# GpSimd takes two of each quarter's eight token tiles at the end of the expert stages

## The diff under test

Of each quarter's eight token tiles, VectorE and ScalarE treat the first six. GpSimd treats the other two with four operations on 128x256 elements: first choice times weight (the weight broadcast along the features), second choice times weight, and two additions to X. It waits for the same transfers, and before the last quarter also for the shared expert's additions. In the last stage the stores wait for GpSimd's count as well.

```diff
-    stored, scaled = sem("stored"), sem("scaled")
+    stored, scaled, pool_step = sem("stored"), sem("scaled"), sem("pool_step")
+    OWN = 6
...
                     sp.wait_ge(w_step, W_STEPS + 2 * q + 2)
+                    sp.wait_ge(pool_step, 3 * q + 3)
...
+            ch = Chain(pool, pool_step, 0)
+            pool.wait_ge(w_step, W_STEPS)
+            for q in range(4):
+                own = slice(q * 8 + OWN, (q + 1) * 8)
+                first, second, part = xs[0][:, own, 0:D], xs[1][:, own, 0:D], X[:, PAD + q * 8 + OWN:PAD + (q + 1) * 8, :]
+                pool.wait_ge(returned[q], 32)
+                if q == 3:
+                    pool.wait_ge(sh_added, NBLK)
+                pool.tensor_tensor(first, first, W0[:, own].unsqueeze(2).to_broadcast([P, 8 - OWN, D]), ALU.mult)
+                ch(pool.tensor_tensor(second, second, W1_[:, own].unsqueeze(2).to_broadcast([P, 8 - OWN, D]), ALU.mult))
+                ch(pool.tensor_tensor(part, part, first, ALU.add))
+                ch(pool.tensor_tensor(part, part, second, ALU.add))
...
-                for t in range(q * 8, (q + 1) * 8):
+                for t in range(q * 8, q * 8 + OWN):
                     last = act.activation(xs[1][:, t, 0:D], xs[1][:, t, 0:D], ACT.Identity, scale=W1_[:, t:t + 1])
...
-                for t in range(q * 8, (q + 1) * 8):
+                for t in range(q * 8, q * 8 + OWN):
                     last = dve.scalar_tensor_tensor(X[:, PAD + t, :], xs[0][:, t, 0:D], W0[:, t:t + 1], X[:, PAD + t, :], ALU.mult, ALU.add)
                 ch(last)
                 dve.wait_ge(scaled, q + 1)
-                part = X[:, PAD + q * 8:PAD + (q + 1) * 8, :]
-                ch(dve.tensor_tensor(part, part, xs[1][:, q * 8:(q + 1) * 8, 0:D], ALU.add))
+                part = X[:, PAD + q * 8:PAD + q * 8 + OWN, :]
+                ch(dve.tensor_tensor(part, part, xs[1][:, q * 8:q * 8 + OWN, 0:D], ALU.add))
```

## The computation

```python
# gelu kind (used twice)
router_probs = softmax(x @ gate_w + gate_b)
expert_values, expert_indices = top_k(router_probs, k=2)
expert_values = expert_values / (sum(expert_values) + 1e-09)
h = gelu(einsum('bsd,edi->bsei', x, ew1) + eb1)
all_outputs = einsum('bsei,eid->bsed', h, ew2) + eb2
moe_out = einsum('bse,bsed->bsd', weights_E, all_outputs)
return x + _mlp(x, sh_w1, sh_b1, sh_w2, sh_b2) + moe_out
# swiglu kind (used twice, behind an attention of its own)
combine = sum(one_hot(topi, N_EXPERTS) * topw[..., None], axis=1)
shared = swiglu(h2, sh_gate, sh_up, sh_down)
eout = einsum('etf,efd->etd', silu(gate) * up, e_down)
spec = einsum('etd,te->td', eout, combine)
return X + (shared + spec)
```

## Where the time went without the edit

| what | value |
|---|---|
| time, median of 3 runs | 2548.61 us (2543.14 to 2552.37) |
| profiled execution: time, span | 2549.16 us, 2547.4 us |
| busy share: TensorE, VectorE, ScalarE, GpSimd | 87%, 68%, 63%, 47% |

### Its profile

One profiled execution on the slowest core, in us unless ns is written; L12 is line 12 of the kernel. 1 busy time (PEld: TensorE's weight loads), 2 busy tenths in 40 slices (PEclk: granted clock), 3 DMA queues, 4 the chain that ended last, 5 costly groups with the idle time before them and its releaser, 6 DMA issues. The chain is left out here.

```text
span 2547.4 us, 59995 instructions
## 1 busy us (share of the span) xinstructions
PE 2211.5 (87%) x18928; PEld 1617.6 (63%) x18928; DVE 1741.5 (68%) x5549; ACT 1592.9 (63%) x3564; POOL 1206.2 (47%) x1722
## 2 busy tenths in 40 slices
PE   8999997999698888997978888799688798888896
PEld 5666665899466565896855555588344455555685
DVE  7788785543777876444767777466787577776566
ACT  5666674576576664675668888333484288885343
POOL 4466664454235555453234665456301245664463
PEclk9999998999799998998979999799898899998998
DMA  8100002123100003223000000222300000002124
GB/s 289 55 8 14 13 12 82 50 72 91 30 2 12 15 18 101 56 71 98 0 6 2 16 16 17 81 71 72 83 1 1 5 2 8 17 16 69 53 75 134
DMA packets 134009, 116.58 MB, mean 46 GB/s; under 512 B 22919, under 2 KB 120213, under 8 KB 131664
## 3 DMA queue, kind: packets, MB, share of 16 engines
q1 hardware_dynamic: 116432, 78.17, 10.8%
q0 software_dynamic: 17280, 34.65, 4.1%
HBM read 58.22 MB, written 56.36 MB: 45 GB/s over the span
## 5 line engine op out<-in xcount | busy, mean ns | idle before, releaser
L1257 ACT ACTIVATE A_Pm<-A_t 128x768 f32<-128x768 f32 (+1 forms) x512 | 468.5, 915 | 131.3 <-PE A_t L1705 127.7
L371 POOL DMA_INDIRECT ybuf<-F_yo,F_idx x284 | 314.0, 1106 | 286.1 <-issue 141.1
L1455 DVE TENSOR_REDUCE A_padm<-A_s 128x4 f32<-128x1024 f32 x264 | 322.9, 1223 | 62.5 <-PE A_s L1697 60.6
L225 POOL DMA_INDIRECT xbuf<-xs,dst x256 | 269.7, 1054 | 104.0 <-issue 58.4
L1732 PE MATMUL A_ot<-A_Pm,A_V 128*32 128x256 f32 (+3 forms) x3640 | 296.8, 390 | 24.9 <-POOL A_Pm L1136 23.0
L741 PE MATMUL F_hb<-F_xT,F_wt 128*128 128x128 f32 x2272 | 307.1, 278 | 1.0 <-issue 0.6
L1705 PE MATMUL A_t<-A_Q,A_K 32*128 32x256 f32 (+1 forms) x2560 | 304.7, 332 | 0.0
L1136 POOL TENSOR_SCALAR_AFFINE_SELECT A_Pm<-A_Pm 128x512 f32<-128x512 f32 x256 | 165.0, 644 | 266.8 <-ACT A_Pm L1257 265.1
L741 PEld LDWEIGHTS F_hb<-F_xT,F_wt 128*128 128x128 f32 x2272 | 275.6, 191 | 10.9 <-issue 5.7
L753 PE MATMUL F_out<-F_WA,F_g 128*128 x1704 | 246.8, 281 | 27.0 <-DVE F_g L571 23.1
L1697 PE MATMUL A_s<-A_K,A_Q 32*128 32x256 f32 (+1 forms) x1584 | 202.3, 332 | 60.2 <-DVE A_padm L1455 46.2
(11 more groups left out here) (428 smaller groups left out, 5003.5 us busy)
## 6 DMA issues: line engine op xcount, KB each, us to landing
F_xr<-xbuf SPq DMA_DIRECT2D x284, 68.0 KB
xbuf<-A_zero SPq DMA_DIRECT2D x16, 1088.0 KB, 18.1
xs<-ybuf SPq DMA_DIRECT2D x32, 512.0 KB, 6.9
ybuf<-F_yo,F_idx POOLq DMA_INDIRECT x284
xbuf<-xs,dst POOLq DMA_INDIRECT x256
F_WA<-in_L_ffn_ew SPq DMA_DIRECT2D x2, 2048.0 KB
F_WA<-in_L_ffn_ew SPq DMA_DIRECT2D x16, 256.0 KB
F_WA<-in_L_ffn_e_gate SPq DMA_DIRECT2D x2, 1024.0 KB
```

The source lines that it names most:

```text
L225: pool.indirect_dma_start(out=G["XBUF"][:, :], out_offset=bass.IndirectOffsetOnAxis(ap=G["dst"][:, t, c:c + 1], axis=0), in_=G["xs"][c][:, ...
L371: pool.indirect_dma_start(out=YBUF[:, :], out_offset=bass.IndirectOffsetOnAxis(ap=idx[n][:, h:h + 1], axis=0), in_=yo[r][:, h, :], in_offs ...
L1257: act.activation(Pm[r][:, j:j + 2, :], tbank[:, :].rearrange("p (j k) -> p j k", j=2)[:, :, 0:PW], ACT.Exp, scale=SCALE).then_inc(t_free, 1)
L1455: last = dve.reduce_max(tops.rearrange("p t j -> p j t"), sbank[:, :].rearrange("p (j t k) -> p j t k", j=2, t=TPS), AX)
```

## Measured

New time over old: 1.0055, so slower.

The changed kernel is slower: 2561.92 us as the median of 19 runs (2552.56 to 2568.15), against 2548.91 us for the kernel before beside it (2538.54 to 2555.23, 19 runs). The ratio is 1.0055, 95% interval 1.0044 to 1.0067, which is 14.0 us more, with 11.2 to 17.1 us inside the interval (the two medians themselves lie 13.0 us apart). The profiled execution has a span of 2561.0 us, 13.6 us above that of before.

The account below looks back on a forecast made before the run. The prediction took the ends of the four expert stages to lie on the path; savings of 2.6, 2.1, 1.0 and 2.2 us sum to 7.9 us, giving 2540.7 us, with 2534 to 2549 us to hold it 8 times in 10.

Parts of the forecast that it names:

- GpSimd's work was put beside VectorE's: At the stage ends, GpSimd's four operations, about 3.0 us a quarter, were to keep pace beside VectorE's smaller share.
- VectorE's own price: Each quarter of a stage end: six weighted additions in 1.64 us and a wide addition of about 0.96 us.
- 1.4 us less in a quarter: VectorE's claimed saving per quarter from treating six of eight tiles, put at 2.6 to 3.3 us in all.
- GpSimd's price: Four operations on 128x256 at about 0.66 to 0.74 us each, with hops about 3.0 us a quarter.
- Likely the last to end, 3.0 us after the last landing: GpSimd was to finish each expert stage, 3.0 us after its last quarter landed; first stage 646.6 for 649.23.
- It will wait for the last landing instead of lagging: VectorE, with quarters landing about 3.1 to 3.5 us apart, was to be idle until the last quarter landed.
- All of these ends lie on the path: The next stage, or the last quarter's store, waits for each stage end, so all savings count: 7.9 us.
- The 2.2 us forecast there: Saving claimed at the end of the last expert stage: 2540.2 for 2542.40.
- the 7.9 us forecast: Sum of the savings claimed at the four stage ends: 2.6, 2.1, 1.0 and 2.2 us.
- The way to the other side: Stage ends: GpSimd at half speed, 6 us a quarter, ending some 8 us later, about 2580 us; slower by over 0.3%: 0.08.

## Looking back

### Why the prediction was wrong

The prediction was 2540.7 us, range 2534 to 2549, with a chance of 0.08 for slower by over 0.3%; the kernel took 2561.92 us, 14.0 us more than before by the ratio. Below, a stage end is the stretch at the end of an expert stage in which the results come back in four quarters: VectorE adds the weighted first choice tile by tile (the weighted additions) and then the second choice of the quarter in one operation (the wide addition).

**The main cause.** VectorE and GpSimd take turns where a GpSimd operation reads SBUF and VectorE's operation has both inputs there. All the work that was moved is of that kind, and of what stayed on VectorE all but the additions of the shared result. While GpSimd worked, one of VectorE's weighted additions got through for each GpSimd operation: six took 3.47 us, where they take 1.67 us with GpSimd's part left out, and eight had taken 2.19 us before. The first stage end grew from 15.48 to 18.66 us, and the four together account for 12.4 us of the 13.6 us between the spans. With the same operations on scratch tensors the kernel kept its loss (ratio 1.0051, stage end 18.66 us); with GpSimd writing only, it was faster than before (0.9978, six additions in 1.66 us); with VectorE's second input in PSUM the six took 1.64 us beside GpSimd's full work, and the kernel took as long as before (1.0007, 0.9991 to 1.0023).

The Trainium skill, page "SBUF — State Buffer", section "Who interferes with whom", states this rule: a VectorE instruction with two SBUF inputs contends with a GpSimd instruction that reads SBUF, not with one that only writes. The traces agree, with 3.47 us for the six beside reads and 1.66 us beside memsets.

**The step that failed: GpSimd's work was put beside VectorE's as if the two were independent.** The prediction took off what VectorE no longer had to do and gave the wait between the two engines no term. In the first stage that term measured 1.8, 2.6 and 1.8 us in the first three quarters (3.47, 4.27 and 3.50 us for six additions that take 1.67 us alone), against the 0.8 us that the smaller share saves in a quarter.

**VectorE's own price, 1.64 us for six additions and 0.96 us for the narrower wide one: right, alone.** With GpSimd's part left out they took 1.67 and 0.96 us. The saving of "1.4 us less in a quarter" was added up wrongly: it is 0.55 + 0.27 = 0.8 us, which gives the 3.3 us for four quarters that the prediction names as its upper figure.

**GpSimd's price, 0.66 to 0.74 us an operation and 3.0 us a quarter: right but for one.** In the first stage fifteen of its sixteen operations took 0.61 to 0.73 us, with the broadcast weights no dearer than the rest (2.94 us in the first quarter), and one took 1.37 us behind VectorE's wide addition. That is the trap: GpSimd's rows look nearly undisturbed, and the bill stands in VectorE's.

**"Likely the last to end, 3.0 us after the last landing": wrong.** Each forecast end was the last landing plus these 3.0 us. In the first stage GpSimd ended at 650.93, 4.7 us after ScalarE started on the last quarter, as it had to wait for VectorE's addition of the shared result; VectorE ended the stage, at 655.03.

**"It will wait for the last landing instead of lagging": wrong.** VectorE did so with GpSimd's part left out (0.52 us idle before the fourth quarter). In the changed kernel VectorE fell further behind: in the first stage it began the last quarter at 652.37, 6.2 us after ScalarE did at 646.21, where the lag had been 2.2 us (645.78 against 643.58).

**"All of these ends lie on the path": wrong for the last stage, in the direction of gain.** There the output stores start at the last landing and move 2 MB without a gap, at about 280 GB/s; the last one lands 8.9 us after the last fetch, in the kernel before and with GpSimd's part left out. With that part left out VectorE's stretch was 2.72 us shorter than in the kernel before, and the stretch to the end of the span only about 0.2 us. The 2.2 us forecast there was not to be had. In the direction of loss the end does lie on the path: in the changed kernel the last store had to wait for VectorE and landed 12.2 us after the last fetch. With nothing on GpSimd at all, and six of eight tiles on the others, the kernel gained 5.6 us (2.0 to 9.1) over the one before: even without the waits less than the 7.9 us forecast, though the interval does not exclude it.

**The way to the other side: the right neighbourhood, the wrong engine and size.** The prediction's strongest rival had GpSimd's operations take twice as long, about 8 us more a stage and 2580 us. GpSimd kept its speed through most of the overlap, VectorE lost it, and the loss was about 3 us a stage.

Left open: the whole execution's granted clock of TensorE was 0.944 before and 0.941 after, and no run tells whether the longer ends cost anything there. The stage ends account for 12.4 us, which lies inside the interval of the 14.0 us (11.2 to 17.1), and no run looked for the rest. All runs fix the share at six tiles of eight; no other split was tried, nor an order of the work in which GpSimd runs only beside VectorE's operations with an input in PSUM.

### What to carry to other kernels

Before moving elementwise work from VectorE to GpSimd, ask what each reads while the other works: if GpSimd reads SBUF and VectorE has both inputs there, they take turns. Here short VectorE operations lost most, since each waited out one of GpSimd's (1.8 us lost beside 2.9 us of GpSimd's work). Work moved beside VectorE operations with an input in PSUM did not slow them here. And read the very end of a kernel separately: when the output transfers set it, an engine that finishes sooner gains nothing there.

### What the runs showed of the hardware

- The operation that waits ends only behind the other. VectorE additions of 0.35 us showed 0.70 to 0.88 us and ended about 0.15 us after GpSimd's operations; a GpSimd operation of 0.61 us showed 1.37 us when VectorE's 0.96 us addition was ahead of it by 0.06 us, and ended 0.47 us after it. In these clear cases the one that starts second pays. Where both start within 0.01 us of each other (637.89 and 637.90, 638.69 and 638.70) VectorE paid though its recorded start is the earlier; so close, the rows do not tell the order.
- With short operations on both sides it settles into one for one: VectorE's starts lie 0.62 to 0.81 us apart, GpSimd's 0.67 to 0.80 us, where VectorE alone needs 0.27 us. So the longer operations, here GpSimd's, set the pace of both.
- GpSimd memsets of 128x512 (0.53 us) cost VectorE nothing (1.66 us for six additions), and VectorE's additions with one input in PSUM lost nothing beside GpSimd's reads (1.64 us for six) and cost GpSimd nothing (0.61, 0.61 and 0.73 us).
